# Three attention layers on one core: the next group's keys and values loaded in eight parts, and a planner's cost without its floor

## The edit

Keys of a group come in six transfers per source (`slot`), and values in one to three. They were sent out all together; now `load_part` sends one key slot (of both sources) or the values of one source at a time, eight parts in all. Each part goes out when all four heads of a unit have been scored, so the parts stand a unit of scores apart in SyncE's order. This holds for the load of group 1 too, which stood ahead of everything else at the start of the attention. In `lay_out`, the cost of a matmul of a piece was at least 90 ns; now it is its columns alone plus 3 ns.

```diff
--- before.py
+++ after.py
@@ -721,8 +721,8 @@
                     if what == "piece":
                         piece = self.pieces[pn % NB][pk]
                         steps.append((what, pn, pk, bank))
-                        tensor += sum(max(cell * w + 3, 90) for _, _, _, w in piece[4])
-                        tensor += sum(max(cell * w * piece[1] + 3, 90) for _, _, w in piece[5])
+                        tensor += sum((cell * w + 3) for _, _, _, w in piece[4])
+                        tensor += sum((cell * w * piece[1] + 3) for _, _, w in piece[5])
                         vector = max(vector, tensor + hop) + 65 + 1.042 * self.width(piece)
                         free[bank] = vector + 140
                         pk += 1
@@ -1094,12 +1094,13 @@
             def v_loads(self):
                 return 2 * self.has_ctx + self.has_own
 
-            def load_keys(self, eng, par, group, own, landed):
+            def load_keys(self, eng, par, group, own, landed, slots=range(6)):
 
                 if not (self.has_own if own else self.has_ctx):
                     return
                 src, c0, w = (k_parts_own.get(self.i), self.own0, S) if own else (k_parts_ctx.get(self.i), 0, C)
-                for slot, part in enumerate(K_PARTS):
+                for slot in slots:
+                    part = K_PARTS[slot]
                     eng.dma_start(self.k[par][slot * DK:(slot + 1) * DK, :, c0:c0 + w],
                                   src[part, group * (G * DK):(group + 1) * (G * DK), :].rearrange("(j d) c -> d j c",
                                                                                                  d=DK)
@@ -1128,11 +1129,14 @@
             def sp(self, eng):
                 copied = {n: r for what, n, _, _, r, _ in self.walk() if what == "peaks"}
 
-                def load_group(group):
-                    for own in (True, False):
-                        self.load_keys(eng, group % 2, group, own, self.k_landed[group % 2])
-                    for own in (True, False):
-                        self.load_values(eng, group % 2, group, own, self.v_landed[group % 2])
+                def load_part(group, part):
+
+                    par = group % 2
+                    if part < 6:
+                        for own in (True, False):
+                            self.load_keys(eng, par, group, own, self.k_landed[par], [part])
+                    else:
+                        self.load_values(eng, par, group, part == 6, self.v_landed[par])
 
                 def store_peaks(n):
 
@@ -1140,7 +1144,7 @@
                     eng.dma_start(self.q[n % NB][PEAK_ROW:SCORE_ROWS].rearrange("p j (s c) -> p (j s) c", s=SPB),
                                   self.peak_rows[0:3 * SPB * G, :]).then_inc(self.peaks_landed, 16)
 
-                load_group(1)
+                group_loading, part = 1, 0
                 for what, n, x, _ in self.steps:
                     b, group = n % NB, n // NB
                     if what == "peaks":
@@ -1149,8 +1153,14 @@
                         eng.wait_ge(self.scores_ready, G * self.count(n + 1))
                         self.load_queries(eng, b, group + 1)
                     elif what == "attend" and x == len(self.units[b]) - 1 and b == NB - 1 and group + 2 < NG:
+
                         eng.wait_ge(self.probs_used, self.attended_after(n))
-                        load_group(group + 2)
+                        assert part == 8
+                        group_loading, part = group + 2, 0
+                    if what == "score" and x[1] == G - 1 and part < 8:
+                        eng.wait_ge(self.scores_ready, G * (self.count(n, x[0]) + 1))
+                        load_part(group_loading, part)
+                        part += 1
                 for b in range(NB):
                     eng.wait_ge(self.q_landed[b], 96 * NG)
                 for par in range(2):
```

## What the kernel has to compute

```python
x = x + _L0_xattn_ref(_layernorm(x), ctx, ctx, ...)   # attention 0: keys and values from ctx, 1601 rows
x = x + _L0_ffn_ref(_layernorm(x), ...)               # attention 1: causal over x itself, rotary; then 8 experts, top 2
x = x + _L1_xattn_ref(_layernorm(x), ctx, ...)        # attention 2: ctx and x itself, causal over x
x = x + _L1_ffn_ref(_layernorm(x), ...)               # one dense feed-forward, layer norm
# in each attention, per head:
scores = einsum('bhqd,bhkd->bhqk', q, k) * scale      # causal ones masked
out = einsum('bhqk,bhkd->bhqd', softmax(scores), v)
```

## Baseline

| | |
|---|---|
| time, median of 3 runs | 3058.49 us (3047.22 to 3058.8) |
| the profiled execution: time, span | 3057.07 us, 3055.4 us |
| TensorE (PE) busy | 2756.5 us, 90% |
| VectorE (DVE) busy | 2016.7 us, 66% |
| ScalarE (ACT) busy | 1690.1 us, 55% |
| GpSimd (POOL) busy | 338.8 us, 11% |
| mean DMA rate | 50 GB/s |

### Its profile

How to read it: one execution, slowest core, us unless ns; L and a number is a source line. 1 busy time by engine, 2 the same in 40 slices (tenths; PEclk the granted TensorE clock), 3 DMA queues, 4 the chain that set the end, 5 groups by cost and what they waited for, 6 DMA issues and landing times. The chain is left out here.

```text
span 3055.4 us, 84454 instructions
## 1 busy us (share of the span) xinstructions
PE 2756.5 (90%) x36030; PEld 1458.2 (48%) x36031; DVE 2016.7 (66%) x3855; ACT 1690.1 (55%) x3631; POOL 338.8 (11%) x508
## 2 busy tenths in 40 slices
PE   7899999998879999945999937999899999999997
PEld 4345555554434444443666623444544544644454
DVE  4599998963489878341222246999798799795123
ACT  2277777785226667821221121677678777878622
POOL 2200000002510111113000061100000000000000
PEclk9799999999989999967999967899999999999999
DMA  7700210001630330062011149000400400000100
GB/s 242 163 11 15 40 30 23 13 3 49 165 75 10 56 52 14 4 222 82 31 31 31 31 124 205 22 8 8 69 13 8 69 13 8 8 3 2 36 7 21
DMA packets 136119, 153.85 MB, mean 50 GB/s; under 512 B 16144, under 2 KB 115033, under 8 KB 135516
## 3 DMA queue, kind: packets, MB, share of 16 engines
q1 hardware_dynamic: 132700, 140.39, 18.7%
q0 software_dynamic: 3072, 8.39, 0.8%
HBM read 95.91 MB, written 52.24 MB: 48 GB/s over the span
## 5 line engine op out<-in xcount | busy, mean ns | idle before, releaser
L987 DVE TENSOR_REDUCE arena<-PS 128x1 f32<-128x512 f32 (+5 forms) x2976 | 1661.6, 628 | 165.3 <-PE PS L868 158.2
L960 ACT ACTIVATE arena<-PS 128x512 f32<-128x512 f32 (+4 forms) x2944 | 1426.9, 617 | 505.3 <-PE PS L868 493.9
L868 PE MATMUL PS<-arena 99*32 99x512 bf16 (+11 forms) x25216 | 1472.7, 360 | 76.5 <-issue 22.2
L868 PEld LDWEIGHTS PS<-arena 96*32 96x32 bf16 (+2 forms) x25216 | 722.5, 97 | 984.0 <-DVE arena L987 251.3
L925 PE MATMUL PS<-arena 128*32 128x512 f32 (+4 forms) x5888 | 750.0, 571 | 7.9 <-issue 5.6
L925 PEld LDWEIGHTS PS<-arena 128*32 128x32 f32 (+1 forms) x5888 | 195.5, 111 | 79.6 <-issue 5.3
L1470 ACT ACTIVATE arena<-PS 128x352 f32<-128x352 f32 x78 | 36.2, 463 | 329.9 <-PE PS L1413 329.9
L1413 PE MATMUL PS<-arena 128*128 x624 | 203.0, 469 | 2.5 <-DVE arena L1600 2.5
L1608 DVE TENSOR_TENSOR arena<-PS,arena 128x352 f32<-128x352 f32 x78 | 40.9, 524 | 200.9 <-ACT arena L1470 200.9
L1074 POOL TENSOR_SCALAR_AFFINE_SELECT arena<-arena 128x512 f32<-128x512 f32 x128 | 81.0, 635 | 693.8 <-ACT arena L960 693.1
L1413 PEld LDWEIGHTS PS<-arena 128*128 128x128 f32 x624 | 113.4, 192 | 65.8 <-issue 16.6
(11 more groups left out here) (140 smaller groups left out, 1461.2 us busy)
## 6 DMA issues: line engine op xcount, KB each, us to landing
arena<-q_parts SPq DMA_DIRECT2D x288, 64.0 KB, 2.4
arena<-k_parts_own SPq DMA_DIRECT2D x48, 256.0 KB, 9.7
arena<-k_parts_ctx SPq DMA_DIRECT2D x48, 200.1 KB, 9.4
q_parts<-arena SPq DMA_DIRECT2D x24, 384.0 KB, 4.4
v_own<-arena SPq DMA_DIRECT2D x32, 256.0 KB, 3.0
arena<-v_own SPq DMA_DIRECT2D x8, 1024.0 KB
v_ctx<-arena SPq DMA_DIRECT2D x24, 256.0 KB, 3.2
arena<-v_ctx SPq DMA_DIRECT2D x8, 768.0 KB
```

The source lines that it names most:

```text
L868: last = eng.matmul(dst[r:end], lhs[:, r:end], rhs, start=start, stop=stop)
L960: eng.activation(self.probs[count % self.DEEP][0:r, j, q0:QB], PS[0:r, bank, q0:QB], ACT.Exp, scale=SCALE).then_inc(self.probs_ready, 1)
L987: eng.tensor_reduce(self.peaks[n % 2][:, G * s + j:G * s + j + heads, c], PS[:, bank, 0:self.width(self.pieces[n % NB][k])].rearrange("p ( ...
```

## On the chip

New time over old: 0.9876, so faster.

The kernel after takes 3017.86 us (median, 3012.72 to 3020.82) where the kernel before takes 3057.43 us beside it: a ratio of 0.9876, 95% interval 0.985 to 0.9902, or 39.6 us less. The profiled execution after has a span of 3014.4 us.

A forecast was written before the change was run, and what follows sets the result against it. TensorE was taken to set the pace in the attentions; of about 43 us in gaps, slow clock and the store wait, the 10.7 us wait nearly whole plus about 20 us would return, about 30 us: 3029 us, range 3004 to 3054.

The forecast's parts named there:

- The mechanism, late instructions behind a burst: Attentions 1 and 2: TensorE's gaps are instructions arriving late while key and value loads fill the DMA engines; 14.7 and 11.3 us.
- The wait for the first store, 10.7 us: Start of attention 1: TensorE waits 10.7 us for the first store of maxima behind group 1's loads; should go nearly whole.
- its way to the other side: Spread loads fill DMA longer, gaps return elsewhere, and new step order loses several us in attention 2; about 3070 us.
- About 20 of 32 us of the gaps: Attentions 1 and 2: of gaps of 14.7 and 11.3 us plus some 6 us slow clock, about 20 us come back.
- The reason given for the loss: Parts leave per unit of scores, but the same bytes at 165 GB/s still nearly fill those units, so some lateness stays.
- The price of a gap: Attentions 1 and 2: granted clock falls to 0.74 around a gap, estimated 1 to 2 us more each, some 6 us.
- The order of steps: Attentions 1 and 2: removing the 90 ns floor may reorder the plan's steps; counted as nothing, give or take 6 us.

## Afterwards

### Why the prediction was right, and which terms were off

The main cause is the loads. With them alone in parts, and the old order of steps, the kernel took 3020.5 us against 3054.1; with the new order alone it took 3048.2. So about 34 of the 39.6 us come from the loads and about 6 from the order. The figures of single stages below come from one profile of each kernel.

**The mechanism, late instructions behind a burst, was right.** The prediction read TensorE's gaps without a releaser as instructions that arrive late while the DMA engines are full. In all ten such gaps of over 1 us, before and after, TensorE went on 1.3 to 1.8 us after a 16 KB instruction block had landed. In the kernel before, that block had begun 15 to 18 us behind the last one, where 7 to 8 us is usual. With the parts two units apart in attention 2, the DMA share fell from 1.09 to 0.55 while keys were loaded, and all 11.7 us of these gaps went. In "Runtime: NRT & Kernel Launch", section "Instruction fetch mechanics", the Trainium skill says that each engine's instructions are refilled in blocks of 16 KiB through a DMA queue of its own, at a cost that is mostly hidden. The trace agrees on the blocks (271 packets, 4.44 MB), but under a full burst the refill was not hidden: gaps of up to 7.84 us.

**The wait for the first store, 10.7 us, went, but the load that caused it took its price elsewhere.** The prediction said that this would come back nearly whole. In attention 1 it did: with the loads in parts and the old order of steps, the kernel was 14.0 us ahead of the kernel before once that store was through. That is more than the wait, because the granted clock stayed low behind it; over the first 100 us of the attention it rose from 0.82 to 0.91. But the same edit moved the first load of attention 2 from ahead of its scores to among them, where it filled the DMA engines (share 1.07 in 1900 to 1920 us) and made gaps of 5.2 and 0.9 us that had not been there. Ahead of the scores the engines had been as full (1.03) without a gap: TensorE did 104 matmuls in 10 us there, and does 196 among the scores. That it outran its instructions only at the faster pace fits these figures; no run tried it. With only the first of the three loads sent at once again in every attention, attention 1 was 11.0 us longer, attention 2 was 8.4 us shorter, and the whole took 3017.8 us, as the kernel after does. The prediction named a gap in a new place only as its way to the other side, and had no term for it; its row of waits in attention 2 began at 1960 us, behind that load.

**"About 20 of 32 us of the gaps" was too little.** With the loads in parts and the old order kept, the two later loads in attention 1 and the two in attention 2 gained 6.1, 6.0, 6.5 and 8.4 us, 27.0 us in all. The reason given for the loss, that a part per unit still nearly fills the DMA engines, was right: over the two later loads of each attention in the kernel after, the share is 0.89 to 1.01 in stretches of 10 us in attention 1, and up to 1.09 in attention 2. But in attention 1 that left only 1.3 of 11.3 us of gaps. In attention 2, which has 4.6 MB of keys and values to a group instead of 2.6 MB (by the sizes of the transfers), the old gaps of 14.7 us shrank to 5.6 us, and the new ones brought the sum back to 11.7 us.

**A term was missing: attention 0.** Its gaps of 4.8 us were left out of the sum. It became 9.9 us shorter, and 8.8 us with the loads alone in parts. Its order of steps did not change, so this belongs to the loads, but for what is chance: with the new order alone, which leaves its steps and its loads as they were, it was 2.8 us shorter.

**The price of a gap was somewhat too small.** The prediction added 1 to 2 us of slow clock to each gap. Behind the six gaps of the kernel before the granted clock stood at the lower of its two levels (1.2 instead of 2.4 GHz) for 4.2 to 6.0 us; straight behind the gap of 7.84 us, eight matmuls that usually take 1.03 us took 1.96 us. If half of that time is lost, a gap costs an estimated 2.1 to 3.0 us beside its own length. In attention 0 this closes: 4.8 us of gaps and 5.1 us of slow clock, against 9.7 us gained over its two later loads. It is not a fixed multiple of the gap: with the parts two units apart 19.9 us of time went with 11.7 us of gaps, while the four gaps above, 26.0 us, gave back 27.0 us, with 3.4 us of gaps left.

**The order of steps was within its bound.** It was counted as nothing, give or take 6 us, and measured 5.9 us less, ratio 0.9975 (0.9965 to 0.9986). Which steps make it was not tried, nor whether the plan came closer to the chip.

The sum was 30 us and the measured gain 39.6, and that they lie this near is in part luck. With the loads alone in parts, the store brought 14.0 us instead of 10.7, the four gaps 27.0 instead of 20, attention 0 8.6 us that were not counted and another place 2.0 us; the new gaps in attention 2 took 9.9 us that were not counted either. That makes 41.7 us in the attentions, of which 6.6 us are lost again in that profile because attention 0 happened to start later.

### What to carry to other kernels

A wait without a releaser in the middle of a run of matmuls is worth holding against the DMA queue that carries instructions: if a block lands just before the engine goes on, a load that nobody waits for is stopping everybody. Cut such loads so that the DMA engines stay below full, and check it in the stretch itself: in attention 2, parts one unit apart still left a share of 1.09, parts two units apart 0.55 while keys were loaded, and that alone was worth another 23 us. Whether the share counts, or how many bytes stand queued ahead of a block, no run here separates: in attention 1 of the kernel after, a share of 1.01 and 0.93 in 1087 to 1107 us left no gap. A load that is moved out of one stage's way lands in another's, so follow it through every stage that shares the code.

### What the runs showed of the hardware

A block of 16 KB of instructions takes 0.9 to 2.0 us to move, but ahead of the gaps it began 7 to 11 us late in the kernel before and 3 to 6 us late in the kernel after, while bulk loads filled the DMA engines, although it stands in a queue of its own (q8 beside q1). "DMA: Bandwidth & Descriptors", section "Queues, rings and completion order", of the Trainium skill has each engine go round its queues a whole packet at a time. No run here shows the packets of an engine one by one, so whether this makes the delay stays open.

SyncE is held up too: a store of 12 KB took 10.00 us to be sent behind 2.6 MB of loads, and 0.75 us where the loads came after it.
